# Loading the query side's position windows as two transfers of 64 rows by 192 columns

## What was changed

The query side's load of one head, 128 rows x 4 blocks x 256 columns, becomes two transfers: rows 0 to 63 with columns 0 to 191, and rows 64 to 127 with columns 64 to 255. Both count on the same semaphore, so what waits for the load waits for twice the count. The key side's load stays one transfer of whole rows.

```diff
--- before.py
+++ after.py
@@ -407,9 +407,10 @@
                     sp.wait_ge(scored, score_count(u - NW, NB - 1) + 1)
                 else:
                     sp.wait_ge(zero_set, 2)
-                dst = bass.AP(winc, (u % NW) * WSLOT, [[NW * WSLOT, P], [WT, NB], [1, WIN]])
-                src = bass.AP(skew_dram, skew_at(u, 0), [[NB * WIN - 1, P], [WIN, NB], [1, WIN]])
-                sp.dma_start(dst, src).then_inc(c_in[u % NW], 16)
+                for r0 in (0, SPAN):
+                    dst = bass.AP(winc, r0 * NW * WSLOT + (u % NW) * WSLOT + r0, [[NW * WSLOT, SPAN], [WT, NB], [1, WIN - SPAN]])
+                    src = bass.AP(skew_dram, skew_at(u, 0) + r0 * NB * WIN, [[NB * WIN - 1, SPAN], [WIN, NB], [1, WIN - SPAN]])
+                    sp.dma_start(dst, src).then_inc(c_in[u % NW], 16)
 
             def load_key_side(u):
                 sp.wait_ge(w_out[1][u % 2], slot_count(u, 2))
@@ -424,7 +425,7 @@
                 sp.wait_ge(m_done, raw_count(u, side) + 1)
                 if u >= SK:
                     v = u - SK
-                    sp.wait_ge((c_in, p_in)[side][v % NW], slot_count(v, NW))
+                    sp.wait_ge((c_in, p_in)[side][v % NW], (2 - side) * slot_count(v, NW))
                 else:
                     sp.wait_ge(gaps_zeroed, 16 * (SK + 1))
                 dst = bass.AP(skew_dram, skew_at(u, side), [[NB * WIN, P], [WIN, NB], [1, P]])
@@ -1288,7 +1289,7 @@
                 o = score_count(u, i)
                 dve.wait_ge(s_ps, o + 1)
                 if i == 0:
-                    dve.wait_ge(c_in[u % NW], slot_count(u, NW))
+                    dve.wait_ge(c_in[u % NW], 2 * slot_count(u, NW))
                 if o >= NS:
                     dve.wait_ge(t_ps, o - NS + 1)
                 w0 = (u % NW) * WSLOT + (WT - P) * i + SPAN
```

## What the kernel has to compute

```python
# 8 sequences, 512 tokens, 16 heads of 8 channels; ATT_SPAN = 64
rel = jnp.arange(t)[None, :] - jnp.arange(t)[:, None]
rel_pos = jnp.clip(rel + ATT_SPAN, 0, 2 * ATT_SPAN - 1)
scores = jnp.einsum('bhqd,bhkd->bhqk', Q, K) * scale
c2p = jnp.einsum('bhqd,shd->bhqs', Q, pos_key) * scale
c2p = jnp.take_along_axis(c2p, rel_pos[None, None, :, :], axis=-1)
...
scores = scores + c2p + p2c
probs = jax.nn.softmax(scores, axis=-1)
ctx = jnp.einsum('bhqk,bhkd->bhqd', probs, V)
```

## Where the time went without the edit

| what | value |
|---|---|
| median of 3 runs | 1188.33 us (1187.77 to 1189.61) |
| the profiled execution's own time | 1186.05 us |
| its span in the profile | 1184.2 us |
| TensorE busy | 1015.3 us (86%) |
| VectorE busy | 747.8 us (63%) |
| ScalarE busy | 725.3 us (61%) |
| GpSimd busy | 626.8 us (53%) |
| DMA traffic | 320.18 MB, 339380 packets, mean 270 GB/s |
| SyncE's DMA queue | 299.60 MB, 80.0% of the 16 engines' time |

### Profiler output for the unedited kernel

One profiled execution on the slowest core, in us unless ns is written; L12 is line 12 of the kernel. 1 busy time (PEld: TensorE's weight loads), 2 busy tenths in 40 slices (PEclk: granted clock), 3 DMA queues, 4 the chain that ended last, 5 costly groups with the idle time before them and its releaser, 6 DMA issues.

```text
span 1184.2 us, 25482 instructions
## 1 busy us (share of the span) xinstructions
PE 1015.3 (86%) x8407; PEld 729.3 (62%) x8407; DVE 747.8 (63%) x2103; ACT 725.3 (61%) x1306; POOL 626.8 (53%) x583
## 2 busy tenths in 40 slices
PE   3059899899979998898999899898998998999980
PEld 2036566665656666566657566565665558999970
DVE  8376567677658775866777577677764553333326
ACT  1027687877777787777778777777896422333330
POOL 4377247547754864695396459535323221444444
PEclk9569899999999998998999899999999999999995
DMA  7989999998999899999999989999993252666646
GB/s 214 319 280 338 305 321 298 310 337 280 324 303 350 279 313 316 290 338 308 337 288 315 316 272 326 306 334 300 315 299 98 71 171 70 204 209 207 207 134 216
DMA packets 339380, 320.18 MB, mean 270 GB/s; under 512 B 23811, under 2 KB 311364, under 8 KB 339108
## 3 DMA queue, kind: packets, MB, share of 16 engines
q1 hardware_dynamic: 320530, 299.60, 80.0%
q10 hardware_dynamic: 14178, 9.57, 2.6%
q0 software_dynamic: 4544, 9.38, 2.2%
HBM read 206.98 MB, written 113.51 MB: 271 GB/s over the span
## 4 chain that ended last, share of the span: by engine, by line
PE 50%; DMA 16%; DVE 15%; SPq 10%; issue 6%; ACT 2%; POOL 1%; DVEq 0%; POOLq 0%; ACTq 0%
PE ps L570 33%; PE ps L692 10%; DMA winc<-skewed 8%; PE ps L573 5%; DMA skewed<-stage 5%; DVE score L1295 4%; SPq L359 2%; DVE stage L1284 2%; SPq L350 2%; PE ps L712 1%; SPq L355 1%; DMA pT<-expert_rows 1%; SPq L344 1%; DVE q_rows L1212 1%; PE ps L871 1%
## 5 line engine op out<-in xcount | busy, mean ns | idle before, releaser
L1092 POOL TENSOR_TENSOR mask_t<-mask_sb,D_sb 128x512 f32<-128x512 f32 x256 | 263.4, 1051 | 312.0 <-DVE stage L1284 298.9
L1295 DVE CUSTOM_DVE_ANT_0 score<-ps,winc 128x512 f32<-128x512 f32 x512 | 331.2, 685 | 124.4 <-PE ps L573 96.1
L960 ACT ACTIVATE score<-score,low 128x512 f32<-128x512 f32 x512 | 342.9, 723 | 59.2 <-DVE low L1295 57.8
L954 ACT ACTIVATE pT<-ps 128x512 f32<-128x512 f32 x512 | 279.1, 596 | 140.3 <-PE ps L692 138.7
L692 PE MATMUL ps<-id_sb,score 128*128 128x128 f32 x2048 | 280.2, 282 | 10.5 <-ACT pT L954 10.5
L692 PEld LDWEIGHTS ps<-id_sb,score 128*128 128x128 f32 x2048 | 243.9, 148 | 13.0 <-issue 11.1
L1284 DVE TENSOR_TENSOR stage<-ps,mask_t 128x512 f32<-128x512 f32 x256 | 166.5, 684 | 60.4 <-DMA skewed<-stage 44.0
L570 PE MATMUL ps<-pT 128*128 128x128 f32 (+1 forms) x940 | 161.0, 328 | 7.8 <-DMA pT<-in_wpq 7.0
L573 PE MATMUL ps<-id_sb,winp 128*128 128x128 f32 x768 | 165.0, 298 | 0.0
L570 PEld LDWEIGHTS ps<-pT 128*128 128x128 f32 x940 | 145.0, 191 | 20.0 <-DMA pT<-in_wpq 7.0
L570 PE MATMUL ps<-k_rows,q_rows 64*128 64x192 bf16 (+3 forms) x1024 | 104.6, 282 | 50.3 <-DVE low L1295 28.4
(11 more groups left out here) (200 smaller groups left out, 1048.4 us busy)
## 6 DMA issues: line engine op xcount, KB each, us to landing
skewed<-stage SPq DMA_DIRECT2D x256, 256.0 KB, 6.1
winp<-skewed SPq DMA_DIRECT2D x128, 512.0 KB, 5.7
winc<-skewed SPq DMA_DIRECT2D x128, 512.0 KB, 7.7
pT<-in_w_cat SPq DMA_DIRECT2D x39, 576.0 KB, 3.9
k_rows<-qk_rows SPq DMA_DIRECT2D x64, 224.0 KB, 4.1
q_rows<-qk_rows SPq DMA_DIRECT2D x32, 256.0 KB, 3.5
qk_rows<-part SPq DMA_DIRECT2D x21, 384.0 KB
qk_rows<-part SPq DMA_DIRECT2D x21, 256.0 KB
```

The source lines that it names most:

```text
L954: act.activation(pT[:, u % NPT, :, i * P:(i + 1) * P], ps[:, PT_BANK + o % 2, :].rearrange("p (n q) -> p n q", n=NB), ACT.Copy).then_inc(p ...
L960: act.activation(score[:, o % NS, :], score[:, o % NS, :], ACT.Exp, scale=-1.0, bias=low[:, o % NS:o % NS + 1]).then_inc(exps, 1)
L1092: pool.tensor_tensor(mask_t[:, raw_count(u, side) % 4, :, :], mask_sb[:, :].unsqueeze(1).to_broadcast([P, NB, P]), D_sb[:, n % 2, side, :, ...
L1295: dve.tensor_tensor_reduce(score[:, o % NS, :], ps[:, ring_bank("s", o), :], winc[:, w0:w0 + T], -1.0, 3.0e38, ALU.add, ALU.min, low[:, o ...
```

## On the chip

The edit cost 1.0% of the run time.

The kernel became slower: 1196.74 us in the median of 4 runs (1193.18 to 1202.37) against 1188.05 us (1182.64 to 1189.61), a ratio of 1.0103 with a 95% interval of 1.0069 to 1.0137. The prediction was 1176 us. It is not the quotient of the two medians (here 1.0073), which in every comparison lies inside the interval.

What follows compares the result with a forecast made beforehand. It took TensorE and the DMA engines as both nearly full in the attention phase, with TensorE leading the chain of waits. Exposed loads -14, skewed writes -5 and added issues +7 gave -12 us, so 1176 us, range 1158 to 1195.

Steps and rivals of the forecast that it cites:

- the saving taken from the bytes alone: Query side's load, attention phase: 128 KB of 512 KB less at 310 GB/s, 1.2 us off each of 12 exposed loads, 14 us.
- The size of the saving: Attention phase's chain of waits: 14 us off the exposed query side loads and about 5 us off the skewed writes.
- the writes queued behind them: Skewed writes, 7.4% of the chain of waits: they queue behind fewer bytes and give about 5 us more.
- The price of the added issues: SyncE, one more issue per load: mostly hidden by waits for VectorE, 0.6 us on each of 12 exposed loads, 7 us added.
- The way to a slower kernel that was named: Query side's load: pieces cost per packet, added issues and completions delay exposed loads 0.9 us each; +11 us, 1199 us; slower at all 0.19.

## Looking back

### Why the prediction was wrong

**The main cause.** A transfer that writes only SBUF partitions 0 to 63, or only 64 to 127, runs slower than one that is spread over SBUF, and the change turned every query side load into two such transfers. The same two transfers of 64 rows by 192 columns, with the same issue time, made the kernel 0.9905 of before when they took even and odd rows, and 1.0103 when they took rows 0 to 63 and 64 to 127. The quotient, 1.020, is about 24 us lost to the choice of rows (roughly 18 to 30 us, with the half widths of both intervals added in quadrature; the medians give 20 us). Without the cut of the columns the same choice cost more: 1.0582 against 1.002, about 67 us. With adjacent DRAM rows written to even and odd partitions the loss was gone (1.0019), so it is on SBUF's side. Whether it is the adjacency of the 64 partitions or their lying in one half of SBUF is not told apart: no run wrote, say, partitions 32 to 95.

**How it works.** The row pieces of a load are single DMA packets. A 768-byte piece takes 36 ns when all 128 partitions or every second one are written. In the changed kernel it takes 36 ns at the fast end, 52 ns in the median and 73 ns at 90%, about twice 36; with 1024 bytes the same three numbers are 46, 65 and 92 ns, again up to the double. That is what two DMA engines in turns on one way into SBUF would look like. The Trainium skill's page "SBUF — State Buffer", section "Door 1: The DMA port swizzle", says that a partition's number decides its port, that partitions 0 to 63 reach only 8 of the 16 ports, and 64 to 127 the other 8. By that rule, if all 16 engines work on such a transfer, two share a port, and by estimate a piece takes up to the double; the 73 and 92 ns agree. No run here shows the ports themselves, only that the choice of the partitions makes the difference.

**The step that failed: the saving taken from the bytes alone.** The forecast divided the bytes that went by the measured rate of 310 GB/s, 0.42 us per load, and by the bytes took 1.2 us off each of some 12 loads that hold up the chain of waits, 14 us in all, whatever rows a transfer holds. What the choice of rows costs it put at nothing, without a reason. In one transfer of all rows the premise holds: packets fell from 46 to 36 ns, and the kernel with that cut alone took 1176.64 us against 1187.85 us, 0.9923 (0.989 to 0.9955). In transfers of rows 0 to 63 and 64 to 127 the piece rose to 53 ns on average from about 48 ns instead, and the queue's packets took 98.7% of the 16 engines' time between 100 and 850 us, with 92.0% when the rows were spread. The changed kernel, over that stretch:

```profile
q1 hardware_dynamic: 253561, 212.46, 98.7%
```

**The size of the saving.** It was put at 14 us for the exposed loads and 5 us for the writes queued behind them, 19 us. The cut of the columns alone, in one transfer of all rows, gave 0.77%, about 9 us (5 to 13 us), half of that. Its chain of waits and the landing of its load, 100 to 850 us:

```profile
by line: PE ps L570 23.7%; PE ps L692 13.7%; DMA winc<-skewed 10.1%; DMA skewed<-stage 7.7%; PE ps L573 7.1%; issue 6.4%; DVE score L1295 5.6%; SPq L350 3.9%; DVE stage L1284 3.4%; SPq L359 2.9%; SPq L344 2.0%; PE ps L712 1.7%; SPq L355 1.5
...
DMA to landing us min/median/max: 5.5/7.0/10.5
```

The load landed in 7.0 us and not 7.7 us in the median, 0.7 us less where 1.2 us were forecast. Its part of the chain fell from 12.4% to 10.1%, 93 to 76 us, but because 9 loads stood there and not 11: those took 8.5 us each in both kernels. The writes' part did not fall (7.4% and 7.7%), so the 5 us do not show. These parts come from one traced execution of each kernel, and the counts are small.

**The price of the added issues.** It was put at 7 us. Two transfers of 64 spread rows with all columns cost 1.002 (1.000 to 1.004), 0 to 5 us, although each issue took SyncE 0.628 us and not the 0.454 us that the estimate used. Two by blocks cost 1.0009 (0.9987 to 1.0031). The reason given, that SyncE mostly waits for VectorE there, holds in part. SyncE's waits for VectorE's `stage` between 100 and 850 us, before and with the 64 spread rows:

```profile
SPq L431 <- DVE stage L1284: 154.2, 71, 6.9
```

```profile
SPq L432 <- DVE stage L1285: 100.8, 53, 6.8
```

They shrank by 53 us, while the issues of this load grew by about 116 x (2 x 0.628 - 0.454) = 93 us.

**The way to a slower kernel that was named.** It gave 1199 us, near the measured 1196.74 us, but for a reason that the runs refute: it had pieces cost by the packet and added issues delay the loads. A 768-byte piece in one transfer of all rows took 36 ns against 46 ns, and the added issues cost 0 to 5 us. The number was close by accident.

**Why the loss reached the end of the kernel.** The piece rose by about 16 ns over the 37 ns of spread rows, which is 512 x 128 x 16 ns / 16 = 66 us per DMA engine over the whole kernel; about 24 us of that came out as time. The engines were nearly full, so the rest went into their last idle time: from 92.0% to 98.7% of 750 us is 50 us. What was over made the other engines wait: of the chain of waits between 100 and 850 us the load had 6.0%, 45 us, with spread rows, and 18.6%, 140 us, in the changed kernel. That the two numbers differ by absorbed idle time is argued from these shares, not tried by itself.

### What to carry to other kernels

Before a DMA is cut to fewer rows, ask which SBUF partitions it writes: transfers of partitions 0 to 63 and 64 to 127 lost more here by their shape (about 24 us) than the 25% fewer bytes gave (about 9 us). Cut columns in one transfer over all partitions, or, where a load must be split, split it by blocks or by even and odd partitions, which cost 0.1 to 0.2% here. The two faster variants, 0.9923 and 0.9905, leave out columns that rows 64 to 127 need, so they measure the price of the shape and are not kernels to use; no run here shows a full window that keeps the saving. When the DMA engines are nearly full (97% here), look at the duration of single packets beside the bytes; a total that goes up while bytes go down points at the shape of the transfers.

### What the runs showed of the hardware that was not expected

Two transfers of 64 rows are not slow as such: the even and the odd partitions in separate transfers wrote 1024-byte pieces in 46 ns, like one transfer of 128. The Trainium skill's page "SBUF — State Buffer", section "Can I just issue two DMAs to hit both halves?", says that only one transfer over all 128 partitions reaches every port. The kernel with even and odd rows took 1.002 of before with pieces at 46 ns, so for interleaved partitions the loss that this would mean did not come, and the measurement decides. For the two halves the section finds that two transfers gain only 6% on one; the packets of 65 ns in the median, against 46 ns, go the same way.

A transfer costs its issuing engine more with 64 rows than with 128, though it has half the pieces: 0.627 us for 64 rows x 4 blocks, adjacent or spread, with 192 or 256 columns, against 0.454 us for 128 rows x 4 blocks and 0.483 us for 128 rows x 2 blocks (medians). Why is open.
